# Score matmuls of four graph attention layers replaced by target rows that go through DRAM, over ten turns

## What was changed

The mask and target values are no longer put in PSUM by TensorE. The target values stand as columns (one per head); VectorE turns them into rows in 32x32 blocks, SyncE sends the rows to a DRAM tensor and, once they have landed, reads them back with a broadcast to all 128 partitions. GpSimd adds the mask to them, ScalarE adds the source values and applies the slope in one Prelu for each head, in place, and VectorE takes the maximum as before. For L1a and L1b, whose tables stand the other way round, TensorE turns one mask per graph, and ScalarE copies it to SBUF. The operations of each engine are cut finer (124 in all, with waits of their own) and have new places; a graph takes eleven turns instead of seven, so 138 turns in all. The buffers grow with it. Projections, products, residuals and normalisation compute the same.

```diff
-SKEW = 6
+SKEW = 10
...
-            def masks_and_t(bank, mask_l, mask_r, t_cols):
-                heads = len(t_cols)
-                mm(bank[:, 0:heads * P], mask_l, mask_r, start=True, stop=False)
-                for k, t_col in enumerate(t_cols):
-                    last = mm(bank[:, k * P:(k + 1) * P], t_col.to_broadcast([P, P]), nident[:],
-                              start=False, stop=(k == heads - 1))
-                return last
...
-                def scores3(i):
-                            ones = ones_r[:].to_broadcast([P, P])
-                            mm(bank_e[:, i, :], m_l, m_r, start=True, stop=False)
-                            mm(bank_e[:, i, :], ones, diag_hi, start=False, stop=False)
-                            mm(bank_e[:, i, :], ones, diag_lo, start=False, stop=True).then_inc(sem("L3_scores1"), 1)
...
+        layers = ("L0", "L1a", "L1b", "L2", "L3")
+        heads = {"L0": 1, "L1a": H1, "L1b": 1, "L2": 1, "L3": H3}
+        t_rows = {k: sb(f"t_rows_{k}", [P, Q]) for k in layers}
+        t_dram = {k: nc.dram_tensor(f"t_dram_{k}", [2, heads[k], P], F32, kind="Internal").ap() for k in layers}
+        t_all = {k: sb(f"t_all_{k}", [P, heads[k], P]) for k in layers}
...
+            def send_one(key, g, at):
+                if g.live:
+                    sp.wait_ge(sem(f"{key}_rows"), g.made())
+                    sp.wait_ge(sem(f"{key}_spread"), 16 * g.made(2))
+                    sp.dma_start(t_dram[key][g.slot(2)].rearrange("h (b n) -> (h b) n", n=Q),
+                                 t_rows[key][at:P:Q, :]).then_inc(sem(f"{key}_sent"), 16)
+            def send_many(key, g, at):
+                    for b in range(P // Q):
+                        sp.dma_start(t_dram[key][g.slot(2), :, b * Q:(b + 1) * Q],
+                                     t_rows[key][b * Q + at:b * Q + at + heads[key], :]).then_inc(sem(f"{key}_sent"), 16)
+            def spread_targets(key, g, pieces):
+                if g.live:
+                    sp.wait_ge(sem(f"{key}_sent"), 16 * pieces * g.made())
+                    if key == "L3":
+                        sp.wait_ge(sem("L3_masked0"), g.made(1))
+                        sp.wait_ge(sem("L3_masked1"), g.made(1))
...
+                    else:
+                        sp.wait_ge(sem(f"{key}_masked"), g.made(1))
+                    src = t_dram[key][g.slot(2):g.slot(2) + 1, :, :]
+                    sp.dma_start(t_all[key][:], src.to_broadcast([P, heads[key], P])).then_inc(sem(f"{key}_spread"), 16)
+            for step in range(G + SKEW):
+                t = Turn(G, step)
...
+                load(t.graph(0))
+                spread_L2(t.graph(7))
+                send_L0(t.graph(2))
+                spread_L0(t.graph(2))
+                send_L1b(t.graph(5))
+                spread_L1b(t.graph(5))
+                send_L3(t.graph(9))
+                send_L1a(t.graph(3))
+                spread_L3(t.graph(9))
+                spread_L1a(t.graph(3))
+                store(t.graph(10))
+                send_L2(t.graph(6))
...
+            def turn_mask(t, g):
...
+                    mm(bank_a[:, 0:P], mask_loop[:, g.slot(LR), :], identb[:], start=True, stop=True)\
+                        .then_inc(sem("mask_turned"), 1)
+                turn_mask(t, t.graph(4))
+                project_L1a_low(t, t.graph(4))
+                project_L1b_first_high(t, t.graph(5))
+                turn_h3(t, t.graph(9))
+                project_L1b_first_low(t, t.graph(5))
+                project_L1b_last(t, t.graph(5))
+                turn_exp_L3_last(t, t.graph(10))
+                turn_exp_L3_first(t, t.graph(10))
+                turn_prob_L1a(t, t.graph(4))
+                product_L3_last(t, t.graph(10))
+                product_L3_first(t, t.graph(10))
+                product_L1a_first(t, t.graph(4))
+                turn_h1(t, t.graph(3))
+                project_L3_last_high(t, t.graph(9))
+                turn_exp_L2(t, t.graph(7))
+                project_L3_last_low(t, t.graph(9))
+                project_L1a_last(t, t.graph(3))
+                turn_exp_L0(t, t.graph(2))
+                product_L1a_last(t, t.graph(4))
+                product_L2(t, t.graph(7))
+                project_L3_first(t, t.graph(9))
+                turn_exp_L1b(t, t.graph(5))
+                product_L0(t, t.graph(2))
+                product_L1b(t, t.graph(5))
+                project_L1a_high(t, t.graph(3))
...
+            def copy_mask(g):
...
+                    activation(mask_turned[:, g.slot(TR), :], bank_a[:, 0:P], ACT.Copy).then_inc(sem("mask_copied"), 1)
+            def leaky_one(key, g, source):
+                act.wait_ge(sem(f"{key}_masked"), g.made())
+                activation(e1[key][:], e1[key][:], ACT.Prelu, bias=source, alpha=SLOPE).then_inc(sem(f"{key}_leaky"), 1)
...
+                    for k in range(i * HB, (i + 1) * HB):
+                        last = activation(eE[:, k, :], eE[:, k, :], ACT.Prelu, bias=st3[:, 0, k:k + 1], alpha=SLOPE)
+                    last.then_inc(sem(f"L3_leaky{i}"), 1)
...
+                copy_mask(t.graph(4))
+                norm_3(t.graph(9))
+                leaky_L3_last(t.graph(10))
+                leaky_L1a(t.graph(4))
+                hT_hi_L3(t.graph(9))
+                leaky_L3_first(t.graph(10))
+                exp_L1a(t.graph(4))
+                exp_L3_last(t.graph(10))
+                exp_L3_first(t.graph(10))
+                pT_L3_last(t.graph(10))
+                leaky_L2(t.graph(7))
+                pT_L3_first(t.graph(10))
+                pT_L1a(t.graph(4))
+                exp_L2(t.graph(7))
+                norm_1(t.graph(3))
+                hT_hi_L1a(t.graph(3))
+                elu_first(t.graph(4))
+                leaky_L0(t.graph(2))
+                relu_L3(t.graph(10))
+                pT_L2(t.graph(7))
+                exp_L0(t.graph(2))
+                pT_L0(t.graph(2))
+                leaky_L1b(t.graph(5))
+                elu_last(t.graph(4))
+                exp_L1b(t.graph(5))
+                norm_2(t.graph(6))
+                pT_L1b(t.graph(5))
+                g_hi_first(t.graph(4))
+                g_hi_last(t.graph(4))
+                norm_0(t.graph(1))
+                values_L3(t.graph(9))
...
-                        tt(nlE[:, half, :], bank_e[:, i, :].rearrange("p (h n) -> p h n", h=HB), ns, ALU.add)\
...
-                        stt(nlE[:, half, :], nlE[:, half, :], SLOPE, nlE[:, half, :], ALU.mult, ALU.min)\
...
+            def rows_one(layer, g):
+                key = f"L{layer}"
+                dve.wait_ge(sem(f"st_made{layer}"), g.made())
+                dve.wait_ge(sem(f"{key}_sent"), 16 * g.made(1))
+                nc.vector.transpose(t_rows[key][:], targets[layer][:]).then_inc(sem(f"{key}_rows"), 1)
+            def rows_L3(g):
+                if g.live:
+                    dve.wait_ge(sem("L3_xl_last"), g.made())
+                    dve.wait_ge(sem("L3_sent"), 16 * (P // Q) * g.made(1))
+                    nc.vector.transpose(t_rows["L3"][:], bank_e[:, 1, B3 - Q:B3]).then_inc(sem("L3_rows"), 1)
...
-                        nid = nident[:].rearrange("p (a n) -> p a n", a=1).to_broadcast([P, HB, P])
-                        for diag, part in ((diag_hi, t3_hi[:].bitcast(F32)), (diag_lo, t3_lo[:])):
-                            t_all = part.rearrange("p (h a) -> p h a", a=1).to_broadcast([P, HB, P])
-                            last = tt(diag, nid, t_all, ALU.mult)
...
+            def masked_one(key, g, m):
+                pool.wait_ge(sem(f"{key}_spread"), 16 * g.made())
+                pool.wait_ge(sem(f"{key}_exp"), g.made(1))
+                tt(e1[key][:], t_all[key][:, 0, :], m, ALU.add).then_inc(sem(f"{key}_masked"), 1)
...
+                    m = mask_turned[:, g.slot(TR), :].rearrange("p (a n) -> p a n", a=1).to_broadcast([P, H1, P])
+                    tt(eB[:], t_all["L1a"][:], m, ALU.add).then_inc(sem("L1a_masked"), 1)
...
+                    tt(eE[:, half, :], t_all["L3"][:, half, :], m, ALU.add).then_inc(sem(f"L3_masked{i}"), 1)
```

More of the change, by code:

```diff
@@ L48, with __init__, in_slot @@
 class Graph:
[L51 to L57, removed]
+    def __init__(self, i, graphs):
+        self.i, self.graphs = i, graphs
+        self.live = 0 <= i < graphs
     def slot(self, ring):
-        return self.offset % ring
+        return self.i % ring
     def made(self, back=0):
[L64 to L71, removed]
+        return min(self.graphs, max(0, self.i + 1 - back))
+    def in_slot(self, ring, back=0):
+        return max(0, (self.i - back) // ring + 1)
 class Turn:
-    def __init__(self, eng, graphs, step, loop=None, kept=None):
-        self.eng, self.graphs, self.step, self.loop, self.kept = eng, graphs, step, loop, kept
+    def __init__(self, graphs, step):
+        self.graphs, self.step = graphs, step
+        self.full = SKEW < step < graphs
     def graph(self, skew):
[L79 to L92, removed]
```

(195 more changed lines are left out.)

1424 lines of the change are left out of this document (738 added, 686 removed).

## The computation

```python
# layer 0 (layers 2 and 3 alike, with their own projections and heads)
e = f1 + jnp.swapaxes(f2, 1, 2)                 # source + target
scores = jnp.where(adj == 0, NEG_INF, leaky_relu(e, 0.2))
attn = jax.nn.softmax(scores, axis=2)
h_prime = jnp.einsum('bnm,bmf->bnf', attn, graph_input)
# layer 1, twice; softmax over the source axis
e = leaky_relu(asrc[:, :, None, :] + adst[:, None, :, :], 0.2)
attn = jax.nn.softmax(jnp.where(mask[..., None], e, NEG_INF), axis=1)
# around each layer
x = x + layer(adj, jnp.maximum(_layernorm(x), 0.0))
```

## Baseline

| | |
|---|---|
| time, median of 3 runs | 3772.31 us (3771.08 to 3775.49) |
| profiled execution: its time, its span | 3771.3 us, 3769.4 us |
| busy share of the span: TensorE, VectorE, ScalarE, GpSimd | 95%, 82%, 52%, 50% |
| share of the chain that ended last: TensorE, VectorE, ScalarE | 73%, 16%, 5% |
| mean granted TensorE clock | 0.986, 1.00 in the steady part |
| second half of layer 3's scores (L527 to L529), one turn | 0.68 us (2008.48 to 2009.16) |
| GpSimd: diagonals (L1158, L1151), per turn | 1465 + 1088 + 202 ns |
| VectorE: 128x512 tensor_tensor or max, 128x128 ones | about 686 ns, 286 to 401 ns |
| ScalarE: 128x128 copy out of PSUM, 128x4 copy | 264 ns, 205 ns |
| DMA of 256 KB x_in and of a 512 KB broadcast, issue to landing | 2.6 us, 4.2 to 5.1 us |

### Profiler output for the unedited kernel

How to read it: one execution, slowest core, us unless ns; L and a number is a source line. 1 busy time by engine, 2 the same in 40 slices (tenths; PEclk the granted TensorE clock), 3 DMA queues, 4 the chain that set the end, 5 groups by cost and what they waited for, 6 DMA issues and landing times.

```text
span 3769.4 us, 75317 instructions
## 1 busy us (share of the span) xinstructions
PE 3567.6 (95%) x25488; PEld 3231.1 (86%) x25488; DVE 3088.7 (82%) x6892; ACT 1949.1 (52%) x4770; POOL 1867.9 (50%) x2852
## 2 busy tenths in 40 slices
PE   3899999999999999999999999999999999999996
PEld 2788888888888888888888888888888888888885
DVE  6788888888888888888888888888888888888874
ACT  2455555555555555555555555555555555555552
POOL 4355455445455545555554554554555545545543
PEclk7999999999999999999999999999999999999997
DMA  3000000000000000000000000000000000000000
GB/s 122 14 20 20 26 20 20 26 20 20 23 23 20 20 26 20 20 26 20 20 26 20 20 26 20 20 26 20 20 26 20 20 26 20 20 23 23 20 16 12
DMA packets 62512, 90.10 MB, mean 24 GB/s; under 512 B 9265, under 2 KB 25777, under 8 KB 62129
## 3 DMA queue, kind: packets, MB, share of 16 engines
q1 hardware_dynamic: 62128, 85.30, 6.9%
HBM read 51.72 MB, written 33.55 MB: 23 GB/s over the span
## 4 chain that ended last, share of the span: by engine, by line
PE 73%; DVE 16%; ACT 5%; issue 4%; POOL 1%; DVEq 0%; ACTq 0%; POOLq 0%
PE bank_c L360 20%; PE bank_b L360 18%; PE bank_e L360 10%; PE bank_e L401 6%; DVE product L805 5%; PE bank_a L368 4%; PE bank_e L380 4%; PE bank_e L335 3%; PE bank_b L335 3%; DVE g L1045 2%; DVE x L831 2%; DVE nlE L1016 2%; DVE nlE L1028 2%; ACT g_hi L740 2%; ACT xa L702 2%
## 5 line engine op out<-in xcount | busy, mean ns | idle before, releaser
L598 ACT ACTIVATE h<-x,rs 128x512 f32<-128x512 f32 x384 | 311.8, 812 | 383.5 <-POOL rs L1114 383.5
L360 PE MATMUL bank_c<-w_hi,g_hi 128*128 128x258 f32 x2048 | 433.2, 293 | 76.4 <-ACT g_hi L740 75.7
L1109 POOL TENSOR_SCALAR rs<-mv 128x1 f32<-128x1 f32 x512 | 142.0, 277 | 688.3 <-DVE mv L798 659.4
L1189 POOL TENSOR_TENSOR nlE<-nlE,nmE 128x512 f32<-128x512 f32 x256 | 265.9, 1038 | 416.1 <-DVE nmE L1036 416.1
L360 PE MATMUL bank_c<-w_lo,g_hi 128*128 128x258 f32 x2048 | 413.3, 283 | 0.0
L360 PE MATMUL bank_b<-w_lo,hT_hi 128*128 128x344 f32 x1536 | 409.3, 321 | 0.0
L360 PE MATMUL bank_b<-w_hi,hT_hi 128*128 128x344 f32 x1536 | 408.7, 320 | 0.0
L360 PEld LDWEIGHTS bank_c<-w_hi,g_hi 128*128 128x128 f32 x2048 | 314.8, 189 | 97.4 <-ACT g_hi L740 96.4
L360 PE MATMUL bank_c<-w_hi,g_lo 128*128 128x258 f32 x2048 | 350.7, 283 | 0.0
L360 PE MATMUL bank_b<-w_hi,hT_lo 128*128 128x344 f32 x1536 | 345.8, 320 | 0.0
L656 ACT ACTIVATE hT_hi<-bank_e 128x512 fp32r<-128x512 f32 x128 | 76.7, 600 | 499.6 <-PE bank_e L352 499.6
(11 more groups left out here) (158 smaller groups left out, 10294.7 us busy)
## 6 DMA issues: line engine op xcount, KB each, us to landing
x_in<-in_x SPq DMA_DIRECT2D x128, 256.0 KB, 2.6
out<-out_sb SPq DMA_DIRECT2D x128, 256.0 KB, 2.0
adj_in<-in_adj SPq DMA_DIRECT2D x128, 64.0 KB, 2.5
pTE<-in_L_gnn_att_src SPq DMA_DIRECT2D x1, 512.0 KB, 4.2
pE<-in_L_gnn_att_dst SPq DMA_DIRECT2D x1, 512.0 KB, 5.1
xl<-in_L_gnn_W SPq DMA_DIRECT2D x1, 512.0 KB, 6.0
x<-in_L_gnn_W SPq DMA_DIRECT2D x2, 256.0 KB, 5.7
out_sb<-in_L_gnn_W SPq DMA_DIRECT2D x2, 256.0 KB, 6.4
```

The source lines that it names most:

```text
L360: last = mm(bank[:, 0:width], a[:, c * P:(c + 1) * P], w[:, c, b * width:(b + 1) * width], start=(first and c == chunks[0] and n == 0), st ...
L598: activation(h[layer][:, 0, :], src, ACT.Relu, bias=rs[layer][:, 2:3], scale=rs[layer][:, 1:2])\
L1189: tt(nlE[:, half, :], nlE[:, half, :], nm, ALU.subtract).then_inc(sem(f"L3_shifted{i}"), 1)
```

## Timing with the edit

The edit saved 12.6% of the run time.

The changed kernel takes 3294.78 us (median; 3290.76 to 3298.76, 4 runs) against 3771.69 us beside it: 0.8735 of the time before, 95% interval 0.872 to 0.875. The direction was forecast; the time lies under the range.

A forecast was written before the change was run, and what follows sets the result against it. The prediction took TensorE's instruction stream as the bound: 28.36 - 3.8 = 24.6 us a turn, plus 0.7 of waiting for ScalarE, 25.3; 128 x 25.3 + 210 = 3448 us. It predicted 3440 us, range 3330 to 3590.

The forecast's parts named there:

- TensorE is the bound and loses 3.8 us in a turn: TensorE's instruction stream, busy 97% of a 28.36 us turn: 3.9 us of score blocks removed, one mask turn (about 0.1) back.
- The floor is 28.36 - 3.8 = 24.6 us: TensorE's floor for a steady turn: the old turn's length less the saving, 24.6 us, with all other engines under it.
- ScalarE comes to 21.0 us, and in strict order makes TensorE wait 0.7 us more: ScalarE's work per turn goes from 15.1 to 21.0 us; at 85% in strict order it adds 0.7, making 25.3.
- The detour through DRAM hides under other graphs: DMAs of the target rows: some 2 us per send, perhaps 4 for the widest spread, under over 15 us of other work.
- Filling and draining cost 210 us: Ends of the run: span less 128 turns, 139 us before, plus about 70 for four more, partly filled turns.
- The other side: Rival: SyncE's queue of in-order sends, spreads and waits, or ScalarE's order, closes a 29 us loop: 3922 us; slower given 0.07.

## Afterwards

### Why the time fell, and where the prediction was too slow

**The main cause.** TensorE's stream of matmuls bounds the changed kernel, and the score matmuls that left it set the new length of a turn. TensorE's work per turn fell from 27.57 to 23.72 us, and the turn from 28.38 to 24.03. With matmuls of the same shapes put back into the changed kernel as idle work, the turn was 27.53 us and the time 3736 us instead of 3295, 1% under the 3770 of the kernel before.

**But in the old order the matmuls alone were worth nothing.** With each score block cut to one small matmul, the kernel took 3810 us against 3770: TensorE then idled 3.7 us in each turn, most of it (2.3 us) behind a tail on VectorE that ends with g_hi, the high half of the activations that layer 1b's projection reads, made by ScalarE. Turns with a granted TensorE clock of 1.00 took 28.2 us there, nearly the old 28.4, and those with a stretch at the lower level 29.4. VectorE's passes alone (over one or four columns instead of 128 or 512, score matmuls kept) gave 3641 us, a turn of 27.4 us. Both together, old order kept, gave 3520 us, a turn of 26.4 us: 1.0 us off the turn for 3.0 us of TensorE's work. The changed kernel is at 24.0. Of the last 2.4 us, 0.5 is TensorE work that the cut kernel still had (24.2 against 23.7); the other 1.9 is waiting that the old order still had (2.2 us) and the new one has not (0.3). In the new kernel VectorE is also 3 us a turn lighter than in that one, so how much of the 1.9 us is owed to places and the ten turns, and how much to VectorE, was not separated. The parts of the change thus work together: the matmuls lower the floor, and the lighter VectorE and the new places, the share of each not known, let the turn come down to it.

**The steps of the prediction**

- *TensorE is the bound and loses 3.8 us in a turn, which come off the turn as long as every other engine stays under the new floor.* Its busy time fell by 3.85 us, and it bounds the changed kernel. The test by the load of the others was too weak, and that it did no harm here is luck in part: in the old order without the score matmuls VectorE's 23.7 us also lay under a floor of 24.8, and the turn was 28.7. It held in the changed kernel, where VectorE came to 17.3 us (18.5 was forecast).
- *The floor is 28.36 - 3.8 = 24.6 us.* This step failed, and here the first part of the miss lies. The old turn held 0.81 us in which TensorE idled, and taking the saving off the turn's length keeps them. They were not a property of TensorE's stream: before, 0.6 us of it was a wait for g_hi, ScalarE's last link behind VectorE's list, which the change makes lighter. With VectorE's passes cut alone, the wait for g_hi was gone and the idle time was 0.16 us; in the changed kernel it is 0.31. The floor should have been built from busy time: 27.57 - 3.8 = 23.8 us. This step cost 0.5 us of a turn, 64 us of the time.
- *ScalarE comes to 21.0 us, and in strict order makes TensorE wait 0.7 us more.* This step failed too, by its load, and is the larger part, 90 us. ScalarE came to 19.3 us. The sum took a duration of 390 ns for each Prelu, but operations that stand ready in a row start before the one ahead has ended: the 1024 Prelus of layer 3 have a mean of 390 ns and are busy 326.2 us together, 319 ns each. The four Prelus of L1a are shortened alike (388 ns by their mean, 317 busy), and together the twelve make 0.9 of the 1.7 us by which the sum was too high. Most of the rest is overlap between operations of different lines: added up line by line, ScalarE's work exceeds the time in which it was busy by 2.4 us a turn before and 2.9 after. At the load that was assumed, the step was nearly right: with three idle copies ScalarE was busy 20.9 us, the turn grew by 0.60 us and the time by 73 us.
- *The detour through DRAM hides under other graphs.* Right. Sends and the widest spread take 7.6 us from first issue to landing, longer than the sum of about 6 that was given; TensorE waits for none of it, GpSimd 21 us in the whole run.
- *Filling and draining cost 210 us.* Right: 217.
- *The other side, a loop through SyncE's queue or ScalarE's order that is longer than the old turn (29 us).* Neither came; with ScalarE loaded to 20.9 us the turn was 24.6. The loop that was near was not named: with about 6 us more on VectorE, the load that it had before, the changed kernel takes 3989 us, a turn of 29.6, in part at the lower clock.

In sum, 3448 - 64 - 90 + 7 = 3301; the 0.05 us that TensorE lost beyond 3.8 and rounding make the rest (6 us) to 3295.

### What to carry to other kernels

When a saving is taken off the engine that is busiest, build the new floor from that engine's busy time, not from the length of the turn, and look at what each of its waits hangs on: a wait goes away if the change lightens the engine at its far end, and grows (to 3.7 us here) if only the near end gets lighter. An engine at 97% beside one at 84% can be bound in part by a loop through both: here the cut on the first alone lost 1%, the cut on the second alone won 3.5%, and both 6.7%. Sum a list of operations by their busy time in a row, not by the mean duration of one.

### What the runs showed of the hardware

**VectorE with two inputs in SBUF is held up by GpSimd.** The same product of 128x512 on VectorE took 1085 ns on average before and 694 after. Rows of the groups by line, before and after (busy, mean ns):

```profile
L805 DVE CUSTOM_DVE_ANT_0 product<-h,t_row 128x512 bf16<-128x512 f32 x256 | 277.6, 1085 | 0.0
```

```profile
L1118 DVE CUSTOM_DVE_ANT_0 product<-h,t_row 128x512 bf16<-128x512 f32 x256 | 177.7, 694 | 0.0
```

The timeline before shows what stood beside it, GpSimd's two diagonals:

```profile
2003.56 1.09 POOL L1158 TENSOR_TENSOR hT_hi<-nident,t_hi 128x512 fp32r<-128x512 f32 x1
2004.00 1.21 DVE L805 CUSTOM_DVE_ANT_0 product<-h,s_row 128x512 bf16<-128x512 f32 x1
2004.62 1.48 POOL L1158 TENSOR_TENSOR hT_lo<-nident,t_lo 128x512 fp32r<-128x512 f32 x1
2005.14 1.52 DVE L805 CUSTOM_DVE_ANT_0 product<-h,t_row 128x512 bf16<-128x512 f32 x1
```

Elsewhere in the turn (begun at 2017.03 and 2017.63) the same two took 0.68 and 0.69 us. The second diagonal ends at 2006.10, and the product, begun at 2005.14, only 0.56 us after that, at 2006.66. This is as the Trainium skill has it (SBUF — State Buffer, "Who interferes with whom"): an instruction of VectorE with two SBUF inputs contends with one of GpSimd that reads SBUF, and whoever comes second waits. With the diagonals gone and the products in other places, VectorE's four products of a turn take 1.2 us less (277.6 + 239.8 us busy before, 177.7 + 96.0 + 87.7 after, over 128 turns), which no count of its own operations shows. In the changed kernel with VectorE loaded, the idle passes of 512 columns, both inputs in SBUF, took 897 ns on average instead of about 686, and GpSimd's shift of layer 3 beside them 1455 ns instead of 1041:

```profile
L1328 DVE TENSOR_TENSOR idle_out<-s_row,t_row 128x512 bf16<-128x512 f32 x768 | 688.9, 897 | 13.2
```

**A shorter load on TensorE can be paid back in clock.** With score blocks of one matmul in the old order, TensorE's waits of 2.3, 1.0 and 0.4 us in each turn came with stretches at the lower level (1.2 GHz): slices of 7.17 us showed a granted clock of 0.76 to 0.78 in every second or third turn, the mean was 0.97 to 0.98, and such a turn took 29.4 us where one at 1.00 took 28.2. In the changed kernel with VectorE loaded it was 0.91, and TensorE's busy time in a turn rose from 23.7 to 26.0 us for the same matmuls. The kernels with up to 2.2 us of waiting a turn, none of it longer than 1.2 us at a time, stayed at 1.00 in the steady part.
